# Stacked query parts, a compared pick matrix, and a first neighbour sum taken source by source

**Profiler page.** The page is one execution under the profiler, slowest core; times in us unless marked ns, Lnnn a source line. Parts: engine busy times, 40 slices in busy tenths (PEclk is TensorE's granted clock), DMA queues, the critical chain, the costliest instruction groups (busy, mean ns, idle before and its releaser), DMA issues. The chain is left out here.

```text
span 2322.3 us, 45018 instructions
## 1 busy us (share of the span) xinstructions
PE 1651.5 (71%) x10229; PEld 1146.5 (49%) x10229; DVE 1376.8 (59%) x3608; ACT 935.3 (40%) x2332; POOL 1190.5 (51%) x1458
## 2 busy tenths in 40 slices
PE   1666665789898999999994566656656666666663
PEld 0222222345454665655563555556555555555553
DVE  8888887633465654333564555565555655565554
ACT  2777775433365432222121333333333333333333
POOL 4444443422354431001114777777777777777772
PEclk9555555599999999999997877776887777777776
DMA  2000000100111111101234444444444444444441
GB/s 75 0 0 0 0 0 18 53 21 27 37 52 49 56 53 30 32 28 32 71 103 165 128 130 130 138 140 139 139 139 135 130 132 138 139 139 139 139 125 48
DMA packets 148866, 188.65 MB, mean 81 GB/s; under 512 B 25795, under 2 KB 117316, under 8 KB 148804
## 3 DMA queue, kind: packets, MB, share of 16 engines
q0 software_dynamic: 38784, 105.96, 16.0%
q1 hardware_dynamic: 110020, 82.00, 11.0%
HBM read 162.82 MB, written 25.04 MB: 81 GB/s over the span
## 5 line engine op out<-in xcount | busy, mean ns | idle before, releaser
L1304 POOL DMA_INDIRECT counts<-keys_values,a_index x808 | 796.9, 986 | 249.9 <-issue 180.0
L813 PE MATMUL z_bank<-y_parts,counts 128*128 128x384 bf16 (+1 forms) x3750 | 664.8, 329 | 4.1 <-DMA y_parts<-in_L_gnn_bq 4.1
L1393 PE MATMUL acc_bank<-counts 128*128 128x136 f32 x1616 | 332.1, 366 | 390.6 <-DVE counts L1507 352.3
L1393 PEld LDWEIGHTS acc_bank<-counts 128*128 128x128 f32 x1616 | 279.1, 252 | 432.0 <-DVE counts L1507 389.1
L813 PEld LDWEIGHTS z_bank<-y_parts,counts 128*128 (+1 forms) x3750 | 369.7, 99 | 237.5 <-issue 12.4
L1499 DVE TENSOR_TENSOR counts<-aq_bank,counts 128x512 f32<-128x512 f32 x202 | 139.7, 692 | 403.8 <-DMA counts<-keys_values,a_index 380.5
L1335 ACT ACTIVATE counts<-a_clipped 128x32 f32<-128x32 f32 x202 | 46.3, 229 | 662.9 <-DVE a_clipped L1512 662.9
L381 POOL TENSOR_TENSOR key_low_build<-iota_b_build,src_cols_build 128x768 bf16<-128x768 bf16 x102 | 151.7, 1488 | 210.7 <-DVE flat_build L452 196.5
L1374 PE MATMUL aq_bank<-counts 128*128 128x128 bf16 x2424 | 243.1, 273 | 18.8 <-DMA a_beta<-in_L_gnn_beta 15.3
L1374 PEld LDWEIGHTS aq_bank<-counts 128*128 128x128 bf16 x2424 | 219.3, 127 | 32.8 <-issue 17.4
L1007 DVE TENSOR_REDUCE z_sum<-z_bank 128x128 f32<-128x384 f32 x150 | 83.6, 557 | 189.7 <-PE z_bank L813 188.7
(11 more groups left out here) (159 smaller groups left out, 2120.3 us busy)
## 6 DMA issues: line engine op xcount, KB each, us to landing
counts<-group_rel_rows SPq DMA_DIRECT2D x34, 768.0 KB
counts<-keys_values,a_index POOLq DMA_INDIRECT x808
self_term<-s_out SPq DMA_DIRECT2D x150, 64.0 KB, 1.6
s_in<-self_term SPq DMA_DIRECT2D x150, 64.0 KB, 1.8
residual<-x_in SPq DMA_DIRECT2D x75, 64.0 KB, 1.6
counts<-query_parts SPq DMA_DIRECT2D x34, 96.0 KB
x_in<-in_x SPq DMA_DIRECT2D x50, 64.0 KB, 1.8
x_in<-residual SPq DMA_DIRECT2D x50, 64.0 KB, 1.9
```

The costliest lines, as they stand in the source:

```text
L813: yield s, nc.tensor.matmul(bank(p, dt)[:, 0:width], counts[:, bass.ds(dt.value(P) + s * NA, P)], y3[(p - 1) % 2][:, s, 0:width], start=s ...
L1304: nc.gpsimd.indirect_dma_start(rows_kv[:, j, c, :], None, v.kv, bass.IndirectOffsetOnAxis(index[:, j, c:c + 1], 0)).then_inc(gathered[j], 16)
L1393: ins = nc.tensor.matmul(acc_bank[ga.slot()][:, 0:TW], pick[:, s2.slot(3), c, :], msg[:, s2.slot(3), c, :], start=j == 2 and c == 0, stop= ...
```

**Old kernel.**

| | before |
|---|---|
| time of the runs | 2324.22 us |
| profiled execution | 2324.4 us, span 2322.3 us |
| busy, share of the span | PE 1651.5 us (71%), DVE 1376.8 (59%), ACT 935.3 (40%), POOL 1190.5 (51%) |
| 60 to 420 us (building counts) | PE busy 237.72 us, DVE 303.37, granted TensorE clock 0.50 |
| 600 to 1200 us (passes) | PE busy 564.54 us, clock 0.98 |
| 1300 to 2320 us (attention) | POOL busy 753.18 us, PE 626.85, DVE 593.38, ACT 380.83, clock 0.75 |
| 1300 to 2320 us, DMA | share 0.44, 131 GB/s |

**Computes.**

```python
def _sage_conv(x, src, dst, Wl, bl, Wr):            # L0, twice, relu between
    agg = segment_sum(x[src], dst) / maximum(cnt, 1)
    out = agg @ Wl.T + bl + x @ Wr.T
    return out / maximum(norm(out), EPS)
...
# L1: h = expmap0(x_tan @ W_self + b_self + mean(x_tan[src]) @ W_neigh + b_neigh), x_tan = logmap0(x)
# L2: three times h @ W_self.T + b_self + mean(h[src]) @ W_neigh.T, relu between
...
def _L3_gnn_ref(x, src, dst, ...):                  # n = 3125, D = 128, H = 8, DH = 16
    Q, K, V = ((x @ W + b).reshape(n, H, DH) for W, b in ((Wq, bq), (Wk, bk), (Wv, bv)))
    score = exp(clip(sum(K[src] * Q[dst], -1) / sqrt(DH), -5, 5))
    wV = segment_sum(V[src] * score[..., None], dst)
    z = segment_sum(score, dst)
    h = layer_norm(x + (wV / (z[..., None] + 0.001)).reshape(n, D), gamma1, beta1)
    return h + relu(layer_norm(h, gamma2, beta2) @ Wo + bo)
...
for L in (L0, L1, L2, L3):
    x = x + L(maximum(layernorm(x), 0))             # x: 3125 x 128 f32; 103125 edges, sorted by dst
```

**Patch.** In attention the three bf16 parts of the queries are stacked along partitions, 42 nodes in each part, so that one matmul to a chunk replaces three; the window of nodes is set anew for each 8 chunks, so a group loads nine pieces of 42 rows by 128 columns in place of one of 128 by 384. The matmul with the identity and ScalarE's copy are gone; VectorE makes `pick` by comparing each edge's node with a row of numbers, between the score product and its reduction. The flag for odd inputs has one more test in the first stage. In the dense passes, pass 0 adds, behind the products of a tile, four matmuls that put one source into the first four sums of pass 1; the last sources follow when the pass ends, and the first four tiles of pass 1 then only turn and multiply. ScalarE also does one Ln of one column at the start of the passes.

```diff
+QW = 42
+QE = 8 * P
+QN = GE // QE
+QLAST = N - QW
...
-FILL = {0: (4, 3, 6), 1: (20, 4, 8), 2: (16, 4, 14), 3: (12, 4, 16), 4: (10, 4, 8), 5: (10, 4, 8)}
+FILL = {1: (20, 4, 8), 2: (16, 4, 14), 3: (12, 4, 16), 4: (10, 4, 8), 5: (10, 4, 8)}
...
-            sp.dma_start(row_base[:, :], t["chunk_first"].rearrange("(p g) -> p g", g=CR)).then_inc(bases_in, 16)
+            sp.dma_start(query_row[:, :], t["query_first"].rearrange("(a n) -> a n", a=1)).then_inc(bases_in, 16)
+            sp.dma_start(row_base[:, :], t["chunk_query_first"].rearrange("(p g) -> p g", g=CR)).then_inc(bases_in, 16)
...
-            chain.step(nc.gpsimd.iota(v.iota[:, :].bitcast(I32), [[1, P]], base=0, channel_multiplier=0))
-            chain.step(nc.gpsimd.tensor_copy(v.iota[:, :], v.iota[:, :].bitcast(I32)))
...
-            dve.wait_ge(bases_in, 48)
-            chain.step(nc.vector.tensor_scalar(row_base[:, :], row_base[:, :], float(LASTBASE), None, ALU.min))
+            dve.wait_ge(bases_in, 64)
+            chain.step(nc.vector.tensor_scalar(row_base[:, :], row_base[:, :], float(QLAST), None, ALU.min))
+            chain.step(nc.vector.tensor_scalar(v.query_bases[:, :], query_row[:, :], float(QLAST), None, ALU.min))
...
+            dve.wait_ge(consts, 1)
+            fails, more = test[:, 0, :], test[:, 1, :]
+            flat_rows = [a[:, :, :].rearrange("p g e -> p (g e)") for a in (row_rel, dst_rows)]
+            chain.step(nc.vector.tensor_scalar(fails, flat_rows[0], float(QW), None, ALU.is_ge))
+            chain.step(nc.vector.scalar_tensor_tensor(fails, flat_rows[1], float(PAD_DST), fails, ALU.is_lt, ALU.mult))
...
-            chain.step(nc.vector.tensor_tensor(fails, after, here, ALU.is_lt))
+            chain.step(nc.vector.tensor_tensor(more, after, here, ALU.is_lt))
+            chain.step(nc.vector.tensor_tensor(fails, fails, more, ALU.max))
...
-            def products_of(p, dt, sources):
+            def product(p, dt, source):
 
                 width = YW + 1 if p == 1 else YW
-                for s in sources:
-                    yield s, nc.tensor.matmul(bank(p, dt)[:, 0:width], counts[:, bass.ds(dt.value(P) + s * NA, P)],
-                                              y3[(p - 1) % 2][:, s, 0:width], start=s == 0, stop=s == NT - 1)
+                return nc.tensor.matmul(bank(p, dt)[:, 0:width], counts[:, bass.ds(dt.value(P) + source * NA, P)],
+                                        y3[(p - 1) % 2][:, source, 0:width], start=source == 0, stop=source == NT - 1)
+
+            def source_for_first_tiles(d):
+
+                (d + 1).count(pe, y_ready)
+                for n in range(AHEAD):
+                    nc.tensor.matmul(z_bank[n][:, 0:YW + 1], counts[:, bass.ds(d.value(NA) + n * P, P)],
+                                     y3[0][:, bass.ds(d.value(), 1), 0:YW + 1].rearrange("p a d -> p (a d)"),
+                                     start=d.k is None and d.c == 0, stop=False)
 
             begun_products = [0] * (PASSES + 1)
...
-                    for _ in products_of(p, Num(n), (source,)):
-                        begun_products[p] = i + 1
+                    product(p, Num(n), source)
+                    begun_products[p] = i + 1
+
+            def finish_first_pass(first):
+
+                for source in range(first, NT):
+                    pe.wait_ge(y_ready, source + 1)
+                    for n in range(AHEAD):
+                        ins = product(1, Num(n), source)
+                        if source == NT - 1:
+                            ins.then_inc(z_ready, 1)
 
             def neighbour_sum(p, dt):
...
+                if begun and p == 1:
+                    stage(lambda d: transpose(p, d), dt, TURNED[p])
+                    stage(lambda d: products(p, d), dt, TURNED[p])
+                    return
                 if not begun:
                     (k - (AHEAD - 1)).count(pe, z_read)
                 first = EARLY if begun else 0
-                for n in range(first, NT):
+                for source in range(first, NT):
                     if begun and dt.c == 0:
-                        pe.wait_ge(y_ready, NT * (p - 1) + n + 1)
-                    for s, ins in products_of(p, dt, (n,)):
-                        if s == NT - 1:
-                            ins.then_inc(z_ready, 1)
-                    if n == max(first, TURN_AT[p][0]):
+                        pe.wait_ge(y_ready, NT * (p - 1) + source + 1)
+                    ins = product(p, dt, source)
+                    if source == NT - 1:
+                        ins.then_inc(z_ready, 1)
+                    if source == max(first, TURN_AT[p][0]):
                         stage(lambda d: transpose(p, d), dt, TURNED[p])
-                    if n == max(first + 4, TURN_AT[p][1]):
+                    if source == max(first + 4, TURN_AT[p][1]):
                         stage(lambda d: products(p, d), dt, TURNED[p])
 
...
-                    filling = dt.k is None and NT <= dt.c and p < 6 and not by_edge
+                    filling = dt.k is None and NT <= dt.c and 0 < p < 6 and not by_edge
...
+                    if p == 0 and not by_edge:
+                        stage(source_for_first_tiles, dt, PEELED - 1)
+
+                if p == 1 and not by_edge:
+                    finish_first_pass(NT + TURNED[0] - PEELED + 1)
+                if p > 1 and not by_edge:
                     begin(p, AHEAD * EARLY)
                 over_tiles(chain, step, TURNED[p])
...
+            if 0 in passes and not by_edge:
+                chain.step(nc.scalar.activation(stat[:, 0, LOG1:LOG1 + 1], one[:, :], ACT.Ln))
...
-        queries = room.take("queries", [P, 2, YW], BF16)
+        queries = room.take("queries", [P, 2, QN, D], BF16)
...
+            sp.dma_start(rel_cols[:, :], v.rel_cols).then_inc(cols_ld, 16)
...
-            def load_queries(g, base):
+            def load_queries(g, bases_):
                 if g.c >= 2:
                     sp.wait_ge(q_done, (g - 1).value(GS))
                     sp.sem_inc(held, 1)
-                sp.dma_start(queries[:, g.slot(), :], v.query_parts[bass.ds(base, P), :]).then_inc(q_ld[g.slot()], 16)
+                for n, base in enumerate(bases_):
+                    for i in range(PARTS):
+                        sp.dma_start(queries[i * QW:i * QW + QW, g.slot(), n, :],
+                                     v.query_parts[bass.ds(base, QW), i * D:i * D + D]).then_inc(q_ld[g.slot()], 16)
 
...
+            nc.gpsimd.iota(iota[:, :].bitcast(I32), [[1, P]], base=0, channel_multiplier=0).then_inc(consts, 1)
+            pool.wait_ge(consts, 1)
+            nc.gpsimd.tensor_copy(iota[:, :], iota[:, :].bitcast(I32)).then_inc(consts, 1)
...
-                if sub(s):
-                    (s + 1).count(act, turned)
-                    nc.scalar.activation(pick[:, s.slot(3), :, :], p_bank[s.slot()][:, :].rearrange("p (c n) -> p c n", c=GC),
-                                         ACT.Copy).then_inc(pick_done, 1)
...
                 if sub(s):
                     if j == 0:
                         (g + 1).count(pe, spread_ready)
-                        g.landed(pe, q_ld)
+                        pe.wait_ge(q_ld[g.slot()], (g.c // 2 + 1) * 16 * QN * PARTS if g.k is None else
+                                   g.k * (16 * QN * PARTS) + (g.c // 2 + 1) * 16 * QN * PARTS)
                     (s - 1).count(pe, prod_done)
                     for c in range(GC):
-                        for i in range(PARTS):
-                            ins = nc.tensor.matmul(q_bank[s.slot()][:, c * P:c * P + P],
-                                                   spread[:, g.slot(), (j * GC + c) * P:(j * GC + c) * P + P],
-                                                   queries[:, g.slot(), i * D:i * D + D], start=i == 0, stop=i == PARTS - 1)
+                        ins = nc.tensor.matmul(q_bank[s.slot()][:, c * P:c * P + P],
+                                               spread[0:PARTS * QW, g.slot(), (j * GC + c) * P:(j * GC + c) * P + P],
+                                               queries[0:PARTS * QW, g.slot(), j * QN // GS, :], start=True, stop=True)
                     ins.then_inc(q_done, 1)
-                    (s - 1).count(pe, pick_done)
-                    for c in range(GC):
-                        ins = nc.tensor.matmul(p_bank[s.slot()][:, c * P:c * P + P],
-                                               spread[:, g.slot(), (j * GC + c) * P:(j * GC + c) * P + P], eye[:, :],
-                                               start=True, stop=True)
-                    ins.then_inc(turned, 1)
...
-            nc.vector.tensor_copy(eye[:, :], v.ident[:, :]).then_inc(eye_ready, 1)
+            dve.wait_ge(cols_ld, 32)
+            chain.step(nc.vector.tensor_copy(query_lane[:, :], v.lane[:, :]))
+            for n in range(1, PARTS):
+                chain.step(nc.vector.tensor_scalar(over[:, :], v.lane[:, :], float(n * QW), float(-QW), ALU.is_ge, ALU.mult))
...
```

(54 more changed lines are left out.)

2 lines of the change are left out of this document (removed).

**Estimate beforehand.** Attention was taken as bound by GpSimd's gathers, nearly the whole 800 us. The terms 1.5 + 2 - 7 + 1 gave about -2.5 us, so 2322 us, range 2311 to 2346.

**Outcome.** The edit hardly moved the run time (+0.4%).

The changed kernel takes 2332.6 us, the median of eight runs (2329.89 to 2338.56), against 2324.01 us for the kernel before: a ratio of 1.004, 95% interval 1.0029 to 1.0051, slower by 0.4%. The profiled execution took 2332.09 us with a span of 2330.1 us.

What follows compares the result with a forecast made beforehand.

Steps and rivals of the forecast that it cites:

- Attention unharmed: Attention: all 808 gathers stay; VectorE's added comparison, 137 us over 202 steps, should fit in its 302.4 us of idle time.
- The clock of pass 0: Pass 0: TensorE busy about 76% against 63%, so its clock likely rises from 0.50, three in four.
- a tile's period in pass 0: Pass 0: TensorE's own chain, 2.3 us a tile, holds with four more matmuls if the clock rises; counted +1 us.
- The first transition: After pass 0: eight source products remain instead of 70, first sum about 7 us earlier, later tiles follow their own chain; -7 us.
- Three more operations in the first stage: Building the counts, ahead of the loop: three more wide VectorE operations, about +2 us.
- The longer list of loads at the start of attention and the last comparison: Attention: the longer load list at the start and the last step's comparison together add +1.5 us.
- The strongest way to the slower side: Pass 0: clock stays at 0.50, 21 tiles grow 1.3 us each, 27 us, ending near 2347 us; slower by over 0.2% 0.32.

**Why the prediction was wrong.**

The prediction put the change at 2322 us within 0.2% of the kernel before, with near-even chances on either side. It took 2332.6 us, 0.4% longer. The time lies in the range that was given, 2311 to 2346 us, but the kernel is slower beyond its interval where hardly any change was forecast, and the steps behind the sum erred on both sides.

- **The main cause.** GpSimd issues 808 indirect gathers one after another through all of attention, with pauses of 0.30 us, and it is the limit there. The new comparison on VectorE reads both of its operands from SBUF. When it is running as a gather begins, the gather waits for its end: 148 gathers were stretched by 42.2 us beside it. Less falls now on the wide bf16 comparison that makes the one-hot matrix of each group (9.6 us, before 23.6) and none on the message product (before 7.4 us), so that the gathers together grew from 796.9 to 819.4 us and their loop from 1042.7 to 1065.4 us. That is 22.7 us of loss. Against it stands what the dense passes gain, 18.0 us when changed alone (2305.8 us). The rest of the change without the dense part cost 25.7 us (2349.4 us).
- **That it is the two SBUF operands.** With the comparison behind the clipping of the scores and its row of numbers in PSUM the kernel took 2300.4 us, 23.6 us less than before the change; with the row in SBUF at the same place it took 2350.4 us. Apart from the one copy of the row to PSUM ahead of the loop, nothing else differed, and 43.0 us of the difference lie in the loop of gathers (1080.3 against 1037.3 us). The same kind of comparison, with an unused result, added to the kernel before cost 25.3 us (2349.1 us), all of it in longer gathers (822.4 us busy) and none in longer pauses (250.0 us, before 249.9).
- **Attention unharmed: the step that failed.** The prediction reasoned that all 808 gathers stay, that VectorE stood idle for 302.4 us in 800, and that 137 us more of its work "should fit". They do fit: VectorE still idles 235.4 us in that stretch ahead of the score product, and the pauses between gathers are unchanged. But the duration of a gather was taken as fixed, 1.29 us with its pause, so the sum put the comparison's effect on the gathers at nothing; measured, their loop grew by 22.7 us. In the trace of the kernel before, gathers beside the wide comparison already took up to 1.75 us, as the one of 1.68 us that begins 0.15 us behind it. A mean of 989 ns beside an undisturbed length of 0.95 us was the sign that VectorE already reached into them.
- **The Trainium skill.** Its page "SBUF — State Buffer", section "Who interferes with whom", says that a VectorE instruction with two SBUF inputs contends with a GpSimd instruction that reads SBUF, and that one with at most one SBUF input does not, outside VectorE's 2-port modes. The traces agree: 148 stretched gathers beside the comparison with both operands in SBUF, none of 161 beside the one with its row in PSUM. The same section infers that such an operation does not stall the descriptor work of a DMA issued by GpSimd; these gathers were held up, and the measurement decides. Whether it is their reading of the row numbers in SBUF or their descriptor work that waits, no run here separates.
- **A second operation of the kind.** With the row in PSUM and the comparison left between score product and reduction, the kernel took only 5.3 us less than with it in SBUF (2327.3 us). The comparison disturbed no gather, but it pushed the message product, which also reads two SBUF operands, 0.6 us back onto the starts of gathers: 132 stretched, 32.8 us. The wide comparison, shifted as well, cost 17.0 us in place of 9.6. For operations with two SBUF operands what counts is which of them runs at the instant when a gather starts, and VectorE's steps keep nearly the same distance from those starts through the loop, since a landed gather releases them.
- **The clock of pass 0: right, its worth undersized.** The rise was called likely, three in four, and the clock is 1.00 where it was 0.50. The prediction took a tile's period in pass 0 as TensorE's own chain, said that it would hold at 2.3 us with four more matmuls, and booked +1 us. That term was mis-sized: the products of a tile fell from 1.22 to 0.70 us and the wait ahead of them from 0.86 to 0.37, so the period fell to 1.9 us, and the last products of pass 0 start 8.3 us earlier in place of 1 us later.
- **The first transition: right, undersized.** Forecast -7 us; the first turn of pass 1 comes 6.6 us after the last products of pass 0 in place of 15.5 us, and the fifth tile's sum 17.5 us after them in place of 27.8: -10.2 us. Most of it, 9.0 us, lies ahead of that first turn. The spacing of the tiles behind it, taken as fixed by their own chain, changed little: 5.3 and 4.5 us before, 4.3 and 4.8 after. Together the dense passes gave 18 us where the sum had 6.
- **The small terms.** Three more operations in the first stage were booked at +2 us; the passes start 0.4 us later. The longer list of loads at the start of attention and the last comparison were booked at +1.5 us; from the last product of the dense passes to the first gather 9.5 us pass, before 9.8, so the loads cost nothing that shows, and the part behind the last gather grew by 0.5 us.
- **What was feared and did not come.** The strongest way to the slower side was a clock that stays at 0.50 and 27 us in pass 0. The kernel ended on the slower side by another way. The lower TensorE clock in attention (0.55 in place of 0.76) and nine query loads in place of one per group cost nothing that shows: the kernel at 2300.4 us has both.

What stays open: between the fifth tile of pass 1 and the first gather the lead over the kernel before shrinks from 18.6 to 15.4 us in the profiled execution; with the dense change alone the first gather came 19.2 us earlier (1224.02 us). It shrinks inside the dense passes, where the last product of the fourth pass comes 16.8 us earlier and that of the seventh 15.1 us. Four profiled executions with the same dense passes and loads start the first gather between 1225.7 and 1228.6 us, so up to 3 us of this is variation between executions or kernels; the reason for the rest is not shown. The instant inside a gather at which it reads was not measured directly; what is shown is that operations with two SBUF operands that are running at its start and end over 0.1 us after it delay it, and that those which begin after its start do not.

**What to carry to other kernels.**

Where GpSimd's issuing of indirect gathers is the limit, count every VectorE operation with two SBUF operands, and a wide bf16 one like the comparison here, as a possible lock on it, and not as free because VectorE has idle time. Compare the longest and the shortest of the like instructions on the limiting engine before its mean is taken as a constant. Put one operand in PSUM where a bank is free, and check what the new operation pushes back behind it. Two changes that act on different stages are best priced and run apart: here one gained 18 us and the other lost 26, and the sum, +0.4%, hid both.

**What the runs showed of the hardware.**

- An indirect gather of 128 rows of 1 KB takes GpSimd 0.95 us undisturbed with 0.30 us between two. If a 0.68 us VectorE operation with two SBUF operands is running at its start, it takes longer by what is left of that operation, less about 0.1 us: 0.12 us where the operation began 0.5 us earlier, 0.50 us where it began just ahead.
- An operation with two SBUF operands and the same size that began after the gather did nothing to it (0.95 us, in 101 gathers of the changed kernel), and neither did one with an operand in PSUM (none of 161 gathers at whose start it was running).
- The wide bf16 comparison (128x3072 with a scalar per partition, 1.01 us) held gathers up in two ways. Where it began about 0.15 us ahead of a gather, the gather ended 0.82 us after it and was stretched by 0.75 us (28 gathers). Where it began up to 0.49 us behind a gather's start, the gather ended 0.12 us after it: stretched by 0.31 us where it began 0.06 to 0.13 us behind (32 gathers), by 0.53 us at 0.27 to 0.41 us (32), by 0.63 us at 0.17 to 0.49 us (27). Where it began 0.49 to 0.56 us behind (six cases), the gather kept its 0.95 us and the comparison itself took 1.16 to 1.24 us.
- TensorE's clock in pass 0 went from 1.2 to 2.4 GHz when four bf16 matmuls a tile, 1.49 us at the lower clock, joined the turning and the products, 0.42 and 1.22 us. In attention it went the other way: a mean of 0.55 over 1000 us, which is 1.2 GHz for about nine tenths of them, when the matmuls of a step fell from 24 to 12 records.
